# Text groups of four rows, and both batches' ends in finer steps: a decoder layer on one core

### What does this kernel compute?

```python
x = x + linear_attention_with_norm(_layernorm(x))
# cross part, features = _layernorm(x):
h = jnp.tanh(txt_proj[:, None, :, :] + feat_proj[:, :, None, :] + b)   # 77 text rows x 512 tokens x 128
rho = jnp.einsum('bftd,d->bft', h, w[:, 0]) + (1.0 - qm)[:, None, :] * NEG
att = softmax(rho)                                                    # over the text rows
txt_h = jnp.einsum('bft,btd->bfd', att, textual_features)
x = x + tanh(txt_h @ Wcw.T + bcw) * features + tanh(txt_h @ Wcb.T + bcb)
# experts, on _layernorm(x):
topv, topi = jax.lax.top_k(logits, 2); probs = softmax(topv)
x = x + sum over e of we[e] * ((silu(((x@w1+b1) * (x@w2+b2)) @ wg + bg)) @ w3 + b3)
```

### What does the change do?

The text groups hold four rows, of which ScalarE takes one by itself, in a ring of eight groups. The first group of each batch is a single row, without an add. The steps of batch 1's attention and of batch 0's end are cut finer, and VectorE takes them between single adds. Batch 1's end, its softmax included, is spread over the tiles of batch 0, and the first tiles' transposes stand ahead of the last group's scores. The copy of the second rows moves from ScalarE to GpSimd (`copy_rows`); batch 1's last rstd comes after three combines, its copy after four and its scatters after six, where the scatters stood after two.

```diff
-RING = 4
-AHEAD = RING - 1
-GROUP = 8
-BY_ACT = 2
+RING = 8
+GROUP = 4
+BY_ACT = 1
...
+        def adds_done(g):
+            return g - g // GROUPS
...
+        attention_pe = {0: ["kq"], 1: ["kE", "AT", "qE", "C"], 2: [5], 7: [8], 8: [9]}
+        attention_dve = {(2, 1): [1], (3, 0): ["k"], (3, 1): ["q"], (4, 0): ["kE"], (4, 2): ["r"], (5, 0): ["AT"],
+                         (5, 1): ["qE", "C"], (6, 0): [5], (7, 2): [6], (8, 0): [7], (9, 2): [8], (10, 1): ["h1T"],
+                         (12, 1): [9]}
+        N0 = GROUPS
+        end_pe = {N0 + 6: [6], N0 + 7: [7], N0 + 9: [9], N0 + 11: [10], N0 + 12: [11, 12]}
+        end_act = {N0 + 3: [1], N0 + 5: [3], N0 + 10: [7]}
+        end_dve = {(N0 + 7, 0): [0], (N0 + 7, 2): ["max"], (N0 + 9, 2): [2], (N0 + 10, 2): [4], (N0 + 12, 0): [5],
+                   (N0 + 13, 0): [6], (N0 + 14, 0): [7], (N0 + 14, 2): ["used", 8], (N0 + 15, 0): [9, "we", "owner"],
+                   (N0 + 15, 2): [10], (N0 + 16, 2): [11], (N0 + 18, 1): [12]}
...
-        chain_at = {0: [4], 1: [5], 2: [6], 3: [7], 5: [8], 6: [9], 8: [10], 9: [11], 10: [12]}
-        SCATTER_AT = 2
+        chain_pe = {4: [6], 5: [7], 6: [9], 8: [10], 9: [11], 10: [12]}
+        chain_z = {0: ["max"], 1: [2], 4: [6], 5: [7], 8: [10], 9: [11], 10: [12]}
+        chain_hT = {2: [4], 3: [5], 5: ["used"], 6: [8, 9, "we", "owner"]}
+        chain_silu, chain_y = {1: [1]}, {2: [3], 5: [7]}
+        RSTD_AT, ROWS_AT, SCATTER_AT = 3, 4, 6
...
+            def copy_rows(b):
+                pool.wait_ge(v["h2"], b + 1)
+                nc.gpsimd.tensor_copy(hrow[:, b, 1, :, 0:D], hrow[:, b, 0, :, 0:D]).then_inc(second_rows, 1)
...
@@ -461,9 +485,13 @@
             rstd_of()
             rstd_of()
             rstd_of()
+            copy_rows(0)
             scatter(0)
-            rstd_of()
             for i in range(NT):
+                if i == RSTD_AT:
+                    rstd_of()
+                if i == ROWS_AT:
+                    copy_rows(1)
                 if i == SCATTER_AT:
                     scatter(1)
                 combine(0, i)
...
-                    nc.scalar.activation(ring[:, slot, i, :], FT[:, b, :], ACT.Tanh,
-                                         bias=txtT[:, b * T + t0 + i:b * T + t0 + i + 1])
-                act.wait_ge(v["added"], g + 1)
-                nc.scalar.activation(ring[:, slot, 0:n - BY_ACT, :], ring[:, slot, 0:n - BY_ACT, :],
-                                     ACT.Tanh).then_inc(a["tanh"], 1)
+                    last = nc.scalar.activation(ring[:, slot, i, :], FT[:, b, :], ACT.Tanh,
+                                                bias=txtT[:, b * T + t0 + i:b * T + t0 + i + 1])
+                if n > BY_ACT:
+                    act.wait_ge(v["added"], adds_done(g))
+                    last = nc.scalar.activation(ring[:, slot, 0:n - BY_ACT, :], ring[:, slot, 0:n - BY_ACT, :],
+                                                ACT.Tanh)
+                last.then_inc(a["tanh"], 1)
...
-                if stage == 6:
-                    act.wait_ge(v["h2"], b + 1)
-                    nc.scalar.copy(hrow[:, b, 1, :, 0:D], hrow[:, b, 0, :, 0:D]).then_inc(second_rows, 1)
...
-            tanh_group(0)
             for g in range(GROUPS):
-                tanh_group(g + 1)
                 if g == 2:
                     attention(1, 2)
-            act_after = {GROUPS + 1: [1], GROUPS + 2: [3], GROUPS + 4: [6], GROUPS + 5: [7]}
-            for g in range(GROUPS + 1, B * GROUPS):
                 tanh_group(g)
-                for stage in act_after.get(g, []):
+            for g in range(GROUPS, B * GROUPS):
+                for stage in end_act.get(g, []):
                     cross_end(0, stage)
-            cross_end(1, 1)
-            cross_end(1, 3)
+                tanh_group(g)
...
+                for stage in chain_silu.get(n, []):
+                    cross_end(1, stage)
                 if n + 1 < TILES:
...
-                for stage in chain_at.get(n, []):
-                    if stage in (6, 7):
-                        cross_end(1, stage)
+                for stage in chain_y.get(n, []):
+                    cross_end(1, stage)
...
+                if stage == "kq":
                     pe.wait_ge(copied["h0T"], b + 1)
                     nc.tensor.matmul(K[:, :], wqkvo[:, 1, :], h0T[:, :], start=True, stop=True)\
                         .then_inc(t["k"], 1)
...
-                if stage == 3:
+                if stage == "kE":
...
+                if stage == "qE":
                     pe.wait_ge(a["qexp"], C * (b + 1))
...
-                if stage == 4:
+                if stage == "AT":
...
+                if stage == "C":
                     pe.wait_ge(v["AT"], b + 1)
...
-            pe_after = {GROUPS + 3: [6, 7], GROUPS + 4: [9], GROUPS + 5: [10, 11], GROUPS + 6: [12]}
             pe.wait_ge(v["txt"], 1)
+            attention(1, 1)
             for g in range(GROUPS):
                 score_group(g)
-                for stage in attention_at[g]:
+                for stage in attention_pe.get(g, []):
                     attention(1, stage)
             cross_end(0, 0)
-            for g in range(GROUPS, B * GROUPS):
+            for g in range(GROUPS, B * GROUPS - 1):
                 score_group(g)
-                for stage in pe_after.get(g, []):
+                for stage in end_pe.get(g, []):
                     if stage == 10:
                         over_bias(0)
                     else:
                         cross_end(0, stage)
-            cross_end(1, 0)
             pe.wait_ge(weights_in, 16 * 4 * E)
             tile_hT(0)
             tile_hT(1)
+            score_group(B * GROUPS - 1)
             tile_up(0)
+            cross_end(1, 0)
             for n in range(TILES + 1):
                 if n + 1 < TILES:
                     tile_up(n + 1)
                 if n + 2 < TILES:
                     tile_hT(n + 2)
+                for stage in chain_pe.get(n, []):
+                    if stage == 10:
+                        over_bias(1)
+                    else:
+                        cross_end(1, stage)
                 if positive(n):
                     tile_down(n - 1)
                 if n < TILES:
                     tile_gate(n)
-                for stage in chain_at.get(n, []):
-                    if stage == 10:
-                        over_bias(1)
-                    else:
-                        cross_end(1, stage)
...
-                if stage == 2:
+                if stage == "k":
...
+                if stage == "q":
                     dve.wait_ge(t["q"], b + 1)
...
-                if stage == 3:
+                if stage == "kE":
...
-                    if b > 0:
-                        dve.wait_ge(t["qET"], b + 1)
-                        nc.vector.tensor_copy(qET[:, :], Q[:, :]).then_inc(copied["qET"], 1)
-                if stage == 4:
+                if stage == "qE" and b > 0:
+                    dve.wait_ge(t["qET"], b + 1)
+                    nc.vector.tensor_copy(qET[:, :], Q[:, :]).then_inc(copied["qET"], 1)
+                if stage == "r":
...
+                if stage == "AT":
...
+                if stage == "C":
...
-                    if b > 0:
-                        dve.wait_ge(t["h1T"], b + 1)
-                        nc.vector.tensor_copy(h1T[:, b, :], M[:, :]).then_inc(copied["h1T"], 1)
+                if stage == "h1T" and b > 0:
+                    dve.wait_ge(t["h1T"], b + 1)
+                    nc.vector.tensor_copy(h1T[:, b, :], M[:, :]).then_inc(copied["h1T"], 1)
...
-            def add_group(g):
+            def add_row(g, i):
 
                 b, t0, n, slot = text_group(g)
-                if g >= RING:
+                if g >= RING and i == 0:
                     dve.wait_ge(t["rho"], g - RING + 1)
-                for i in range(n - BY_ACT):
-                    last = nc.vector.tensor_scalar(ring[:, slot, i, :], FT[:, b, :],
-                                                   txtT[:, b * T + t0 + i:b * T + t0 + i + 1], None, ALU.add)
-                last.then_inc(v["added"], 1)
+                ins = nc.vector.tensor_scalar(ring[:, slot, i, :], FT[:, b, :],
+                                              txtT[:, b * T + t0 + i:b * T + t0 + i + 1], None, ALU.add)
+                if i == n - BY_ACT - 1:
+                    ins.then_inc(v["added"], 1)
...
                 if stage == 0:
                     dve.wait_ge(t["rho"], GROUPS * (b + 1))
                     nc.vector.tensor_copy(rhoT[:], bank[7][:, :]).then_inc(v["rhoT"], 1)
+                if stage == "max":
                     dve.wait_ge(t["rhoT"], b + 1)
...
+                if stage == "used":
...
+                if stage == "we":
...
+                if stage == "owner":
...
-            for g in range(AHEAD):
-                add_group(g)
-            for g in range(GROUPS - 1):
-                if g + AHEAD == GROUPS:
-                    dve.wait_ge(copied["FT"], 2)
```

(44 more changed lines are left out.)

### What did one profiled run look like?

The page is one execution under the profiler, slowest core; times in us unless marked ns, Lnnn a source line. Parts: engine busy times, 40 slices in busy tenths (PEclk is TensorE's granted clock), DMA queues, the critical chain, the costliest instruction groups (busy, mean ns, idle before and its releaser), DMA issues.

```text
span 253.3 us, 3818 instructions
## 1 busy us (share of the span) xinstructions
PE 177.2 (70%) x1268; PEld 128.3 (51%) x1268; DVE 136.6 (54%) x492; ACT 137.6 (54%) x248; POOL 85.5 (34%) x88
## 2 busy tenths in 40 slices
PE   7869956986098666749383997786799999981000
PEld 7559841442022213122013997775699999980000
DVE  2728899689948898875517843631353332320000
ACT  2220259999879898657723665530456666651000
POOL 3171380002100010067000330077564474777841
PEclk9998997799659978867779797998999999998555
DMA  5799409900000000001708920011889634433342
GB/s 115 116 335 326 152 0 233 208 3 0 1 3 0 0 0 3 1 32 42 204 5 341 386 22 0 4 43 46 187 238 378 218 34 82 45 32 32 32 70 41
DMA packets 27168, 25.38 MB, mean 100 GB/s; under 512 B 2143, under 2 KB 24797, under 8 KB 27117
## 3 DMA queue, kind: packets, MB, share of 16 engines
q1 hardware_dynamic: 21277, 21.24, 28.2%
q0 software_dynamic: 5296, 3.65, 11.2%
q10 hardware_dynamic: 576, 0.26, 0.4%
HBM read 9.62 MB, written 7.39 MB: 67 GB/s over the span
## 4 chain that ended last, share of the span: by engine, by line
PE 44%; DVE 31%; ACT 6%; issue 4%; POOL 4%; another core or an unknown queue 4%; DMA 3%; POOLq 0%; DVEq 0%; ACTq 0%
DVE ring L964 12%; PE bank L769 11%; PE bank L674 9%; PE bank L759 9%; PE bank L780 5%; ACT ring L519 3%; PE bank L613 3%; POOL total L431 3%; DVE stats L872 2%; DMA total<-shared 1%; DMA shared<-in_x_dram 1%; POOL rstd L367 1%; PE bank L651 1%; DVE moments L875 1%
## 5 line engine op out<-in xcount | busy, mean ns | idle before, releaser
L519 ACT ACTIVATE ring<-ring 128x3072 f32<-128x3072 f32 (+1 forms) x20 | 52.7, 2633 | 15.9 <-DVE ring L964 15.9
L674 PE MATMUL bank<-ring,w_pad 128*32 128x512 f32 x308 | 48.2, 742 | 14.0 <-ACT ring L519 14.0
L431 POOL DMA_INDIRECT total<-shared x30 | 46.7, 1558 | 22.4 <-DMA total<-shared 9.1
L964 DVE TENSOR_SCALAR ring<-FT,txtT 128x512 f32<-128x512 f32 x114 | 49.3, 503 | 2.1 <-PE bank L674 2.1
L367 POOL TENSOR_TENSOR rstd<-var_eps,minus_half 128x4 f32<-128x4 f32 x8 | 8.9, 1115 | 90.8 <-DVE var_eps L877 90.8
L674 PEld LDWEIGHTS bank<-ring,w_pad 128*32 128x32 f32 x308 | 10.2, 127 | 42.5 <-issue 24.5
L419 POOL DMA_INDIRECT sent<-hrow,slot x16 | 16.6, 1039 | 34.2 <-DVE slot L1065 16.6
L1116 DVE COPY hT<-bank 128x128 f32<-128x128 f32 x30 | 8.7, 289 | 34.9 <-PE bank L613 30.6
L516 ACT ACTIVATE ring<-FT,txtT 128x512 f32<-128x512 f32 x40 | 26.5, 712 | 0.3 <-DVE FT L955 0.3
L769 PE MATMUL bank<-shared,wall 128*128 128x128 f32 x128 | 18.5, 291 | 5.2 <-DVE shared L1107 5.2
L613 PE MATMUL bank<-ident 128*128 128x128 f32 x136 | 18.7, 305 | 1.5 <-POOL ident L359 1.5
(11 more groups left out here) (182 smaller groups left out, 245.4 us busy)
## 6 DMA issues: line engine op xcount, KB each, us to landing
ring<-wall SPq DMA_DIRECT2D x14, 640.0 KB, 4.5
wall<-in_L_ffn_w_dram SPq DMA_DIRECT2D x24, 128.0 KB, 4.8
wall<-in_L_ffn_wg_dram SPq DMA_DIRECT2D x8, 256.0 KB, 4.7
sent<-pad_row SPq DMA_DIRECT2D x2, 975.0 KB, 8.5
shared<-sent SPq DMA_DIRECT2D x2, 780.0 KB, 6.7
total<-pad_row SPq DMA_DIRECT2D x2, 320.0 KB, 6.3
shared<-in_x_dram SPq DMA_DIRECT2D x2, 256.0 KB, 5.2
total<-start_rows SPq DMA_DIRECT2D x2, 256.0 KB, 4.3
```

The lines of the kernel that those rows point to most:

```text
L431: nc.gpsimd.indirect_dma_start(out=total[b][side], out_offset=bass.IndirectOffsetOnAxis(ap=hs[:, b, i, TOK:TOK + 1].bitcast(U32), axis=0), ...
L519: nc.scalar.activation(ring[:, slot, 0:n - BY_ACT, :], ring[:, slot, 0:n - BY_ACT, :], ACT.Tanh).then_inc(a["tanh"], 1)
L674: mm = nc.tensor.matmul(bank[7][q * QW:(q + 1) * QW, :], w_pad[:, QW - 1 - row:2 * QW - 1 - row], ring[:, slot, i, :], start=(row == 0), s ...
L964: last = nc.vector.tensor_scalar(ring[:, slot, i, :], FT[:, b, :], txtT[:, b * T + t0 + i:b * T + t0 + i + 1], None, ALU.add)
```

### How fast was the old version?

| | us |
|---|---|
| time before, median of 3 runs (lowest to highest) | 255.18 (252.04 to 258.14) |
| the profiled execution's own time | 255.3 |
| its span in the trace | 253.3 |
| PE busy | 177.2 |
| ScalarE (ACT) busy | 137.6 |
| VectorE (DVE) busy | 136.6 |
| GpSimd (POOL) busy | 85.5 |

### Did it help?

Change in run time: -6.3%.

The changed kernel takes 239.86 us (median of 10 runs, 236.54 to 243.46) against 255.57 us before (10 runs, 252.04 to 258.14): a ratio of 0.9365, 95% interval 0.9304 to 0.9425. By the medians it is 15.7 us faster. The profiled execution took 238.53 us.

The account below looks back on a forecast made before the run. ScalarE's tanh calls bound the text stage, GpSimd's combines the end: scores 122, slots 150.6, scatters done 160.8, last combine 218, tail 11, so span 229, plus 2 us outside it: 231 us, range 220 to 243.

Parts of the forecast that it names:

- two main mechanisms: Text stage: ScalarE's 15.9 us of waits fall to 4; GpSimd: six combines go ahead of batch 1's scatters, leaving 24.
- its third, the spreading of batch 1's end over the tiles: Between scores and slots: batch 1's softmax steps now lie between tiles, taking 5 us off the 33.6 us.
- ScalarE's waits of 15.9 us shrink to 4, its calls on the added rows grow by 3.8 us.: Text stage: waits fall 11.9 us; each six-row call becomes two on three, 0.21 us more, 18 times.
- The scores end near 122.: End of text stage: 131.4 - 11.9 + 3.8 - 1.5, the last for a last group half as long.
- Scores to slots and first scatter 28.6 us, 5 less than the 33.6 of before, as batch 1's softmax goes between tiles.: Batch 1's routing: 5 us off the first gate's 8.1 us wait puts the slots at about 150.6.
- Scatters right behind the slots, done at 160.8.: GpSimd: batch 1's scatters follow the slots of about 150.6 and are done at 160.8.
- 24 combines left at 2.49 us.: GpSimd behind the scatters: at the present pace of 2.49 us the last combine starts at 218.
- TensorE is through before that.: Tile stage: TensorE should be through its tiles before GpSimd's last combine starts at 218.
- The fear of the prediction: Strongest contrary case: text waits stay, calls grow 3.8 us, routing keeps 33.6 us and slips 12.4 us; 262 us.

### Why was the prediction right in its direction and range, and 9 us too low?

The main cause of the measured outcome is waiting that was taken off one chain, text stage, then batch 1's routing, then its scatters, then GpSimd's combines, at two places. The text stage's scores end earlier: with the changed text stage alone the kernel took 245.99 us against 256.34, 10.4 us less. And six combines instead of two run before GpSimd waits for batch 1's slots: with that alone it took 249.68 us, 6.7 us less. With these two together and nothing else of the change it took 239.54 us, no more than the whole change's 239.86. In the text stage the gain lies where VectorE does batch 0's end between the adds for batch 1: there ScalarE's waits for adds fell from 10.8 to 0.1 us.

The forecast was 231 us, in a range of 220 to 243. Its two main mechanisms hold, fewer waits in the text stage and combines that run while GpSimd would wait for slots; its third, the spreading of batch 1's end over the tiles, doesn't. Of the 24 us that it summed up 15.7 came, as most terms below erred to the same side.

- *ScalarE's waits of 15.9 us shrink to 4, its calls on the added rows grow by 3.8 us.* The waits held: 4.6 us. The calls' durations grew by 3.2 us, but calls that follow each other overlap: from start to start eight rows took 3.88 us before and 2 x 1.99 us now, 1.8 us more over 18 groups. The prediction didn't say which part of the change takes the waits away. It is the single steps: groups of four with the steps in their old bundles had 14.0 us of waits again and took 247.15 us. With the finer steps and groups of eight the waits for batch 1's adds were 0.6 us; that kernel still took 254.84 us, as it waited elsewhere, so what the smaller groups add is open.
- *The scores end near 122.* Missed by 2.6 us: they end at 124.6. With the changed text stage alone they did end at 122.3. The step that failed: the prediction didn't ask what stands ahead of the last group's scores. There the change puts the first tiles' transposes, and tile 0's waited 3.30 us for batch 0's scattered rows.
- *Scores to slots and first scatter 28.6 us, 5 less than the 33.6 of before, as batch 1's softmax goes between tiles.* This step failed. From the scores to the first scatter it took 32.1 us, and to the writing of the slots 30.2 us (154.85 less 124.62), where it was 32.8 before. The 8.1 us from the scores to the first gate, from which the 5 were taken, are time of tile 0, and TensorE itself waited for 5.2 of them; batch 1's slots need the softmax wherever it stands. With batch 1's softmax put back ahead of tile 0 the slots were written 30.4 us after the scores, so the spreading is worth 0.2 us on this path, and that kernel was as fast (239.54 us).
- *Scatters right behind the slots, done at 160.8.* The sixth combine waited for its tile's result until 154.64 and so started as the slots came; the scatters started at 156.76, 1.9 us behind the slots, and ended at 167.02. That is 6.2 us late: 2.6 from the scores, 3.5 from there to the first scatter, 0.1 in the scatters.
- *24 combines left at 2.49 us.* 59.1 instead of 57.3 us, and the pace, taken over from before, had in part another reason: between 171 and 187 us it now waited for tiles' results, 2.27 and 2.54 us at the longest. Their results come behind a stall of VectorE from 161.9 to 169.6 us, whose cause is open.
- *TensorE is through before that.* True, but only just. The last result of a tile was ready at 223.9 us, 2.2 us ahead of the last combine's start at 226.14; before the change it was ready at 230.0, 12.2 us ahead of it.

These misses give 8.1 us of the 9; the profiled execution ran 1.3 us under the median, and the time behind the last combine's start was 0.3 us shorter than reckoned. The fear of the prediction, waits that stay and scatters that slip by five combines to 262 us, came true in one combine alone, the 1.9 us between slots and scatters.

Why the spreading of batch 1's end brings nothing shows beside the kernel with the old tile stage (its profiled execution took 240.51 us, 1.0 over its median). With the spreading the first gate came 4.0 us after the scores instead of 8.1, but the scores ended 1.6 us later behind the transposes (124.6 against 123.0), and from the first gate to the slots it took 26.3 us instead of 22.4. ScalarE's timeline of the changed kernel, from the first tile on, and at the last tile, and a line of TensorE's show part of that:

```profile
128.86 1.28 ACT L592 ACT_TABLE_LOAD   x1
130.15 0.63 ACT L592 ACTIVATE s<-bank,cols 128x128 f32<-128x128 f32 x2
130.79 1.28 ACT L555 ACT_TABLE_LOAD   x1
132.09 0.47 ACT L555 ACTIVATE att<-rho 128x320 f32<-128x320 f32 x1
...
133.35 1.28 ACT L592 ACT_TABLE_LOAD   x1
...
223.53 0.37 ACT L602 ACTIVATE shared<-bank,shared 128x128 f32<-128x128 f32 x1 [0.80 <-PE bank L805]
```

```profile
135.34 2.07 PE L784 MATMUL bank<-hT,wall 128*128 128x128 f32 x8 [2.91 <-DVE hT L1152]
```

Batch 1's exp now comes between two silu calls and costs two more table loads of 1.28 us each; before, one load stood ahead of the tiles. VectorE waits 2.89 us for that exp, and TensorE 2.91 us for VectorE's next hT. Behind that wait, from 135.3 to 138.2 us, TensorE's granted clock was 0.50, the lower of its levels of 1.2 and 2.4 GHz, and these eight matmuls took 2.07 us; at a granted 1.00, from 138.2 us on, eight of the same kind took 1.06. The Trainium skill's page ScalarE: Activation LUTs, section What ACT_TABLE_LOAD costs, gives about 1283 ns for a load, and the trace agrees. The same section adds about 1380 ns of drain to each switch. Here the silu ends at 130.78, the load starts at 130.79 and the exp at 132.09, so this switch took 1.3 us, and the measurement decides.

### What carries over to other kernels?

An in-order engine that waits for a late input while finished work lies behind the wait should do that work first: moving one call site behind four more of its loop's turns was worth 6 to 7 us of 256. Cutting a bundle of steps and putting them singly between the adds that feed a bottleneck engine took away its waits, 10.8 us of them here. But a step that is moved ahead of its input makes an in-order engine wait, and the engines behind it too: with groups of eight that lost more than the finer steps had won. Before moving work ahead of the last item of a stage, look up when its input lands: here it held the last scores up by 3.3 us.

### What did the runs show of the hardware that had not been expected?

GpSimd's scatter issues kept a pace of 1.26 to 1.33 us for batch 1 in every kernel. Among batch 0's scatters one took 2.5 to 5.5 us in each of the five kernels with the finer steps at batch 0's end (2.91 us in the changed kernel, at 109.07 us), and none took over 1.28 us in the three without them. What held it up is open.

Also open is a stall while batch 1's scatters are issued or just after: VectorE idled 5.8 us before the change and 7.7 us after it, 5.2 to 9.2 us over all the kernels here, ScalarE stood for part of the same time, and no engine of the core released them in the profile.
